# Rounding to fp4 through the exponent bits, and another order of the feed-forward pairs on TensorE

### What does this kernel compute?

```python
_GRID = [0.0, 0.5, 1.0, 1.5, 2.0, 3.0, 4.0, 6.0]
_MID  = [0.25, 0.75, 1.25, 1.75, 2.5, 3.5, 5.0]
def fp4_quant_dequant(x):
    xb = x.reshape(x.shape[:-1] + (x.shape[-1] // 16, 16))
    scale = jnp.maximum(jnp.max(jnp.abs(xb), -1, keepdims=True) / 6.0, 1e-12)
    xn = xb / scale
    idx = jnp.searchsorted(_MID, jnp.abs(xn))
    return (_GRID[idx] * jnp.sign(xn) * scale).reshape(x.shape)
def fp4_linear(x, w):
    return jnp.einsum('bsk,nk->bsn', fp4_quant_dequant(x), fp4_quant_dequant(w))
gate = fp4_linear(x, w_gate)          # 128 -> 352
y = fp4_linear(x, w_up)               # 128 -> 352
out = fp4_linear(silu(gate) * y, w_down)   # 352 -> 128
...
x = x + attention0(layernorm(x)) + feed_forward0(layernorm(x))
x = x + attention1(layernorm(x)) + mixture_of_experts1(layernorm(x))
```

### Which lines change?

The rounding no longer compares the scaled size with the seven midpoints. It scales the signed value, takes its exponent bits with a bitwise and, forms from them a rounder (a power of two times 1.5), adds that and subtracts it again, and multiplies by the block's scale; signs and absolute values are not made any more, so ACT loses its two passes in each pair and two on the whole input. On PE, and to match on ACT, the stages of the pairs are in another order: the gate and up products of pair p + 1 stand between the turn of the hidden tile of pair p - 1 and its down product, and x is turned two pairs ahead.

```diff
@@ -35,6 +35,15 @@
+I32 = mybir.dt.int32
+EXPONENT = 0x7F800000
+ROUNDER = 1.5 * 2 ** 22
+TIES_DOWN = 1.0 - 2.0 ** -22
@@ -119,7 +128,7 @@
         xn = sb("xn", [P, T, D], scope=s1)
         xq = sb("xq", [P, T, D], scope=s1)
         fa = sb("fa", [P, T * D], scope=s1)
-        fsg = sb("fsg", [P, T * D], scope=s1)
+        above_fa = sb("above_fa", [P, T * D], scope=s1)
         fsc = sb("fsc", [P, 2, T * D // BLOCK], scope=s1)
         NW = 6 * P + INNER
         wraw = sb("wraw", [P, NW], scope=s1)
@@ -559,26 +568,24 @@
         def prob_at(j):
             return sum(TB - x for x in range(j)) * P
-        def quantize(dve, c, src, n, a_, acc, sgn, sc, dst, abs_ready, sign_ready):
+        def quantize(dve, c, src, n, y, step, sc, dst, before_last):
             def blocks(x):
                 return x.rearrange("p (n k) -> p n k", k=BLOCK)
+            def spread(x):
+                return x.unsqueeze(2).to_broadcast([P, n, BLOCK])
             scale, inv = sc[:, 0, 0:n], sc[:, 1, 0:n]
             c.link(dve.tensor_reduce(scale, blocks(src), AX, ALU.max, apply_absolute_value=True))
             c.link(dve.tensor_scalar(scale, scale, 1.0 / 6.0, 1e-12, ALU.mult, ALU.max))
             c.link(dve.reciprocal(inv, scale))
-            abs_ready()
-            c.link(dve.tensor_tensor(blocks(a_), blocks(a_), inv.unsqueeze(2).to_broadcast([P, n, BLOCK]), ALU.mult))
-            c.link(dve.tensor_scalar(acc, a_, 5.0, 2.0, ALU.is_gt, ALU.mult))
-            for mid in (3.5, 2.5):
-                c.link(dve.scalar_tensor_tensor(out=acc, in0=a_, scalar=mid, in1=acc, op0=ALU.is_gt, op1=ALU.add))
-            c.link(dve.tensor_scalar(acc, acc, 2.0, None, ALU.mult))
-            for mid in (1.75, 1.25, 0.75, 0.25):
-                c.link(dve.scalar_tensor_tensor(out=acc, in0=a_, scalar=mid, in1=acc, op0=ALU.is_gt, op1=ALU.add))
-            sign_ready()
-            c.link(dve.scalar_tensor_tensor(out=acc, in0=acc, scalar=0.5, in1=sgn, op0=ALU.mult, op1=ALU.mult))
-            return dve.tensor_tensor(blocks(dst), blocks(acc), scale.unsqueeze(2).to_broadcast([P, n, BLOCK]), ALU.mult)
+            c.link(dve.scalar_tensor_tensor(out=blocks(y), in0=blocks(src), scalar=TIES_DOWN, in1=spread(inv), op0=ALU.mult, op1=ALU.mult))
+            c.link(dve.tensor_scalar(step.bitcast(I32), y.bitcast(I32), EXPONENT, None, ALU.bitwise_and))
+            c.link(dve.tensor_scalar(step, step, 1.0, ROUNDER, ALU.max, ALU.mult))
+            c.link(dve.tensor_tensor(y, y, step, ALU.add))
+            c.link(dve.tensor_tensor(y, y, step, ALU.subtract))
+            before_last()
+            return dve.tensor_tensor(blocks(dst), blocks(y), spread(scale), ALU.mult)
@@ -1702,7 +1709,7 @@
             last.then_inc(wt_done, 1)
             pe.wait_ge(wT_done, 3)
-            def gate_up(p):
+            def turn_x(p):
                 if p == 0:
                     pe.wait_ge(xq_done, 1)
@@ -1712,6 +1719,9 @@
                 for y in range(2):
                     last = pe.transpose(bank[0][:, 2 * P + P * y:3 * P + P * y], xq[:, 2 * p + y, :], ident[:, :])
                 last.then_inc(x_turned, 1)
+            def gate_up(p):
                 pe.wait_ge(xT_done, 2 * p + 2)
                 if p:
                     pe.wait_ge(hid_done, p)
@@ -1732,12 +1742,8 @@
                     last = pe.matmul(bank[5][:, at:at + H0], xnT[:, 2 * P * p + P * y:2 * P * p + P * y + P], wgate[:, 0:H0], start=True, stop=True)
                 last.then_inc(g_mm, 1)
-            gate_up(0)
-            gate_logits(0)
-            for p in range(FP):
-                if p + 1 < FP:
-                    gate_up(p + 1)
-                    gate_logits(p + 1)
+            def turn_hidden(p):
                 pe.wait_ge(hq_done, p + 1)
                 pe.wait_ge(hT_done, 2 * p)
                 pe.wait_ge(ffn_added, p)
@@ -1746,12 +1752,31 @@
                         w = min(P, INNER - P * c)
                         last = pe.transpose(bank[6 + y][0:w, P + P * c:2 * P + P * c], hq[:, y, P * c:P * c + w], ident[:, :])
                 last.then_inc(h_turned, 1)
+            def down(p):
                 pe.wait_ge(hT_done, 2 * p + 2)
                 for y in range(2):
                     for c in range(3):
                         w = min(P, INNER - P * c)
                         last = pe.matmul(bank[6 + y][:, 0:D], hqT[0:w, y, c, :], wdT[0:w, c, :], start=(c == 0), stop=(c == 2))
                 last.then_inc(down_done, 1)
+            turn_x(0)
+            gate_up(0)
+            turn_x(1)
+            gate_logits(0)
+            for p in range(FP + 1):
+                if p >= 1:
+                    turn_hidden(p - 1)
+                if p + 1 < FP:
+                    gate_up(p + 1)
+                if p >= 1:
+                    down(p - 1)
+                if p + 2 < FP:
+                    turn_x(p + 2)
+                if p + 1 < FP:
+                    gate_logits(p + 1)
             end_phase(pe)
             pe.wait_ge(bias_in, 16)
             for i in range(T):
@@ -1966,9 +1991,6 @@
         def _(act):
             act.wait_ge(var_done, 1)
             act.activation(stats[:, 0, :], stats[:, 1, :], ACT.Sqrt).then_inc(std_done, 1)
-            act.wait_ge(norm_done, 1)
-            act.activation(fa[:, :], xn[:, :, :].rearrange("p t d -> p (t d)"), ACT.Abs).then_inc(sign_done, 1)
-            act.activation(fsg[:, :], xn[:, :, :].rearrange("p t d -> p (t d)"), ACT.Sign).then_inc(sign_done, 1)
             act.wait_ge(wt_done, 1)
             act.wait_ge(ld1, 112)
             for m in range(2):
@@ -1976,42 +1998,40 @@
             act.copy(wdT[:, 0:2, :], bank[2][:, 0:2 * P].rearrange("p (c d) -> p c d", c=2))
             act.copy(wdT[0:INNER - 2 * P, 2, :], bank[2][0:INNER - 2 * P, 2 * P:3 * P]).then_inc(wT_done, 1)
-            def begin_pair(p):
+            def keep_x(p):
                 act.wait_ge(x_turned, p + 1)
                 act.wait_ge(gu_done, 2 * p)
                 act.copy(xqT[:, :, :].rearrange("p y w -> p (y w)"), bank[0][:, 2 * P:4 * P]).then_inc(xT_done, 1)
                 act.copy(xnT[:, 2 * P * p:2 * P * p + 2 * P], bank[0][:, 0:2 * P]).then_inc(xT_done, 1)
+            def gate(p):
                 act.wait_ge(gu_done, 2 * p + 1)
                 act.wait_ge(hid_done, p)
                 act.activation(silu_g[:, :, :], gate2, ACT.Silu).then_inc(silu_done, 1)
-            def sizes(p):
-                act.wait_ge(hid_done, p + 1)
-                act.wait_ge(hq_done, p)
-                act.activation(fa[:, 0:2 * INNER], hid[:, :, :].rearrange("p y w -> p (y w)"), ACT.Abs).then_inc(hsign_done, 1)
-            def signs(p):
-                act.activation(fsg[:, 0:2 * INNER], hid[:, :, :].rearrange("p y w -> p (y w)"), ACT.Sign).then_inc(hsign_done, 1)
+            def keep_hidden(p):
+                act.wait_ge(h_turned, p + 1)
+                act.wait_ge(down_done, p)
+                act.copy(hqT[:, :, 0:2, :], turn2[:, :, 0:2 * P].rearrange("p y (c w) -> p y c w", c=2)).then_inc(hT_done, 1)
+                act.copy(hqT[0:INNER - 2 * P, :, 2, :], turn2[0:INNER - 2 * P, :, 2 * P:3 * P]).then_inc(hT_done, 1)
             def keep_logits(p):
                 act.wait_ge(g_mm, p + 1)
                 act.copy(gates[:, 2 * P * p:2 * P * p + 2 * P], bank[5][0:5 * H0, 0:2 * P]).then_inc(g_raw, 1)
                 act.copy(sb_tok[:, 2 * p:2 * p + 2, :].rearrange("p t h -> p (t h)"), bank[5][:, 2 * P:2 * P + 2 * H0]).then_inc(g_raw, 1)
-            begin_pair(0)
-            sizes(0)
-            signs(0)
+            keep_x(0)
+            gate(0)
+            keep_x(1)
             keep_logits(0)
-            for p in range(FP):
+            for p in range(FP + 1):
+                if p >= 1:
+                    keep_hidden(p - 1)
                 if p + 1 < FP:
-                    begin_pair(p + 1)
-                    sizes(p + 1)
-                act.wait_ge(h_turned, p + 1)
-                act.wait_ge(down_done, p)
-                act.copy(hqT[:, :, 0:2, :], turn2[:, :, 0:2 * P].rearrange("p y (c w) -> p y c w", c=2)).then_inc(hT_done, 1)
-                act.copy(hqT[0:INNER - 2 * P, :, 2, :], turn2[0:INNER - 2 * P, :, 2 * P:3 * P]).then_inc(hT_done, 1)
+                    gate(p + 1)
+                if p + 2 < FP:
+                    keep_x(p + 2)
                 if p + 1 < FP:
-                    signs(p + 1)
                     keep_logits(p + 1)
                 if p == FP - 2:
                     act.wait_ge(g_raw, 2 * FP)
@@ -2164,26 +2184,17 @@
             layernorm(dve, seq, res, xn, xnT, 0)
             dve.tensor_copy(stats[:, 3, 0:1], stats[:, 2, 0:1]).then_inc(norm_done, 1)
             xf = xn[:, :, :].rearrange("p t d -> p (t d)")
-            quantize(dve, seq, xf, T * D // BLOCK, fa[:, :], fc[:, :], fsg[:, :], fsc,
-                     xq[:, :, :].rearrange("p t d -> p (t d)"),
-                     lambda: dve.wait_ge(sign_done, 1), lambda: dve.wait_ge(sign_done, 2)).then_inc(xq_done, 1)
```

(17 more changed lines are left out.)

### What does the profiler show before the change?

The page is one execution under the profiler, slowest core; times in us unless marked ns, Lnnn a source line. Parts: engine busy times, 40 slices in busy tenths (PEclk is TensorE's granted clock), DMA queues, the critical chain, the costliest instruction groups (busy, mean ns, idle before and its releaser), DMA issues. The chain is left out here.

```text
span 3302.8 us, 74706 instructions
## 1 busy us (share of the span) xinstructions
PE 2799.4 (85%) x27685; PEld 1932.7 (59%) x27685; DVE 2513.2 (76%) x4548; ACT 1627.2 (49%) x3792; POOL 1339.6 (41%) x2151
## 2 busy tenths in 40 slices
PE   0466999675999999999999999999867488888888
PEld 0354444464777777777777777777656372222223
DVE  8898788794787868788687877876577467877775
ACT  1233999684434334443434334344366355555555
POOL 0000223312565655656566565655564504311111
PEclk9887999897999999999999999999889689999999
DMA  1000665686123242232323233133187321111111
GB/s 58 1 0 24 227 237 239 250 267 158 34 75 67 44 86 62 57 68 69 52 67 81 43 77 70 43 73 70 44 279 226 126 55 36 35 24 21 20 28 28
DMA packets 487649, 290.82 MB, mean 88 GB/s; under 512 B 402899, under 2 KB 447507, under 8 KB 478483
## 3 DMA queue, kind: packets, MB, share of 16 engines
q1 hardware_dynamic: 478070, 256.64, 28.8%
q10 hardware_dynamic: 4608, 16.78, 1.6%
q0 software_dynamic: 4608, 12.59, 1.1%
HBM read 155.92 MB, written 129.99 MB: 87 GB/s over the span
## 5 line engine op out<-in xcount | busy, mean ns | idle before, releaser
L2457 DVE TENSOR_REDUCE mx<-banks 128x2 f32<-128x1024 f32 (+3 forms) x384 | 358.2, 956 | 106.5 <-PE banks L1882 84.9
L2148 ACT ACTIVATE probs<-banks 128x1024 f32<-128x1024 f32 (+3 forms) x384 | 306.9, 810 | 246.1 <-PE banks L1904 239.1
L1131 ACT COPY xs<-banks 64x64 f32<-64x64 f32 (+2 forms) x640 | 166.1, 260 | 397.3 <-PE banks L963 394.2
L832 POOL TENSOR_SCALAR xc<-xc,halves 128x64 f32<-128x64 f32 (+1 forms) x256 | 192.3, 751 | 360.9 <-DVE xc L1311 348.3
L1686 POOL TENSOR_SCALAR_AFFINE_SELECT probs<-probs 128x256 f32<-128x256 f32 x256 | 103.7, 407 | 523.9 <-ACT probs L2148 523.7
L963 PE MATMUL banks<-xc,ssm 64*64 64x16 f32 (+2 forms) x5120 | 250.3, 217 | 36.5 <-issue 34.6
L963 PEld LDWEIGHTS banks<-xc,ssm 64*64 64x64 f32 x5120 | 209.8, 135 | 115.8 <-issue 57.0
L1761 PE MATMUL banks<-wproj,xnT 128*128 128x512 f32 x512 | 265.3, 600 | 0.6 <-DVEq L484 0.6
L1311 DVE SCALAR_TENSOR_TENSOR xc<-xc,halves,banks 64x64 f32<-64x64 f32 (+1 forms) x512 | 159.9, 312 | 111.5 <-PE banks L974 105.4
L1121 ACT COPY ssm<-banks 16x64 f32<-16x64 f32 (+2 forms) x896 | 215.9, 241 | 50.8 <-PE banks L935 38.6
L1156 ACT COPY ah<-banks 128x768 f32<-128x768 f32 x128 | 102.2, 798 | 254.8 <-PE banks L995 254.8
(11 more groups left out here) (361 smaller groups left out, 6768.5 us busy)
## 6 DMA issues: line engine op xcount, KB each, us to landing
proj_s<-prj SPq DMA_DIRECT2D x32, 2048.0 KB, 6.8
qkv_t<-proj_s SPq DMA_DIRECT2D x32, 1536.0 KB
ka<-proj_s ACTq DMA_DIRECT2D x32, 512.0 KB, 4.8
mem_s<-o_sb SPq DMA_DIRECT2D x32, 512.0 KB, 2.6
om<-mem_s SPq DMA_DIRECT2D x32, 512.0 KB, 3.9
om<-proj_s SPq DMA_DIRECT2D x32, 512.0 KB, 4.8
nblk_s<-ssa POOLq DMA_DIRECT2D x32, 256.0 KB, 4.6
blk_s<-res SPq DMA_DIRECT2D x16, 512.0 KB, 4.0
```

Of the source, the lines that this page charges most:

```text
L832: pool.tensor_scalar(inverse_of(k, lv + 1)[:, :, w:2 * w], inverse_of(k, lv), halves[:, lv, 1:2], None, ALU.mult).then_inc(half_set, 1)
L1131: last = act.copy(xs[right, k % 2, 0:4 * (SUB << lv)], products(k, lv, out_)[right, :])
L2148: act.activation(probs[:, s % 2, :, at:at + w], slot_of((kind, s, k))[:, :, 0:w], ACT.Exp, scale=D1 ** -0.5).then_inc(b_read, 1)
L2457: dve.tensor_reduce(mx[:, s % 2, c, :, t:t + 1].rearrange("p e a -> p (e a)"), slot_of((kind, s, k))[:, :, 0:w], AX, ALU.max).then_inc(a_r ...
```

### What were the times without the change?

| | before |
|---|---|
| median of 3 runs | 3304.03 us (3299.87 to 3309.81) |
| span of the profiled execution | 3302.8 us |
| PE, DVE, ACT, POOL busy | 2799.4, 2513.2, 1627.2, 1339.6 us |
| DVE busy from 20 to 80 us | 59.16 us |
| DVE busy from 200 to 300 us | 96.05 us |
| PE busy from 200 to 300 us | 67.40 us |
| PE busy from 400 to 500 us | 100.00 us |

### What happened to the run time?

Faster: a run takes 3.1% less time than it did.

The changed kernel took 3200.06 us (median of 4 runs, 3198.55 to 3203.10), the kernel before beside it 3306.92 us (median of 4 runs). The medians differ by 106.9 us. The ratio on record is 0.9686, with a 95% interval of 0.967 to 0.9702, which makes 104 us of 3306.92, within 98.5 to 109.

What follows compares the result with a forecast made beforehand. DVE was taken to bound the feed-forward stage, with PE close behind after the change. Savings of 32.7 us at the start, 58 in the pairs and 1 at the end made 92 us: 3304 - 92 = 3212 us, range 3196 to 3232.

Steps and rivals of the forecast that it cites:

- DVE sets the pace and the barrier passes the gain on: Feed-forward stage: DVE busy 96.05 of 100 us; projections wait for the last addition, so the stage's saving shortens the whole time.
- The start: Ahead of the first pair: five passes less on the input, 22.1 us, and eight on the weights, 10.6 us; 32.7 us.
- The pair: Each feed-forward pair loses five DVE passes, 4.46 us, and goes from 12.18 to 8.3 us; 15 x 3.9 = 58 us.
- end 1: End of the feed-forward stage: the last pair takes as long as before, counted as 1 us saved.
- DVE alone at 7.7 us a pair: Feed-forward pairs with PE at the full clock: 7.7 us a pair, 3203 us in all.
- PE close behind DVE: In the pairs: PE has 8.2 us of work at clock 0.76, close to the 7.7 us DVE alone would allow.
- The new order covers PE's waits: In the pairs: PE's waits for ACT's copies are covered by the new order; with PE's stages exposed, 9.5 us and 3230 us.
- the last pair pays: Stage end: ACT's 3.71 us sigmoid pass stands ahead of the next-to-last pair's copies, so the last pair takes as long as before.
- The rival, a lower clock behind the stage: Stages behind: TensorE at a lower clock gives back the 92 us and 20 more, 3324 us; chance of slower 0.02.

### Why was the prediction right?

The forecast was 3212 us, within 3196 to 3232 us; measured were 3200.06 us. It held, with the time 12 us below the forecast and near the low end of the range. The gain forecast was 92 us; in the stage it was 104.5 us, and the medians differ by 106.9.

**The main cause.** The fp4 rounding on VectorE (DVE) needs five passes over its data fewer (eight on the weights), and from the end of the loads to the barrier behind the feed-forward part VectorE sets the pace, but for a wait of some 10 us ahead of the first pair and the last rounds. With the new rounding alone, the pairs in their old order, the kernel took 3195.46 us, against 3303.20 us for the kernel before, measured beside it, and as little as with both changes; with the new order alone it took 3308.48 us. Four passes put back into each pair, at 892 ns each, cost 58.4 us. ScalarE (ACT) lost its passes for absolute values and signs as well, but they had held up nothing. All waits of DVE in the kernel before, from 100 to 330 us (us in total, times, longest):

```profile
DVE hid L2187 <- PE banks L1720: 10.8, 1, 10.8
...
DVE res L2191 <- PE banks L1753: 5.5, 1, 5.5
...
DVE sb_tok L2212 <- ACT sb_tok L1999: 2.6, 1, 2.6
```

The only one for ACT is for a copy of the gate logits, once.

**DVE sets the pace and the barrier passes the gain on: right.** DVE was busy 96.05 us of 100 in the pairs before and 94.93 after; there it waited for TensorE (PE) in four of the pairs, 0.38 us each, and longer only in the last two. The last addition ended 104.5 us earlier in the profile, and what follows took 2979.7 us before and 2982.9 us after.

**The start, forecast at 32.7 us from the passes saved: 34.9 us.** The input's rounding gave 22.2 us for the forecast 22.1, the weights' 11.6 for 10.6, and 1.0 us more came from the first pair's products on PE, 4.09 us instead of 5.06. That the weights came so close is in part luck, since two errors nearly cancel: a tensor_scalar for their signs, priced at 1.325 us, had taken 4.06 us, and went, while another operation grew by 1.95 us (2.15 instead of 0.20 us, both by the fill described at the end). With only the start changed the kernel took 3272.18 us, 34 us less by the row of the last addition.

**The pair, forecast at 8.3 us: 7.63 us. This term was mis-sized**, by 10 of the 12.5 us that the sum of 92 us (start 32.7, pairs 58, end 1) fell short of the stage's 104.5. The step was to take PE's 8.2 us of work in a pair from the stretch before, at its granted clock of 0.76, as the bound of the new pair. After the change PE's work is 83.39% of 7.63 us = 6.4 us a pair at a granted clock of 0.95. The same matmul of the gate and up products shows it (duration min/median/max); first the kernel before:

```profile
L1720 PE MATMUL banks<-wguT,xqT x128: 458/564/957, 113.7 to 300.5; 128*128 128x352 f32 x128
```

and the kernel after:

```profile
L1730 PE MATMUL banks<-wguT,xqT x128: 459/459/956, 79.8 to 195.5; 128*128 128x352 f32 x128
```

The fastest are alike, the median fell from 564 to 459 ns: PE works denser and is granted the upper of its two levels, 2.4 GHz, most of the time, instead of alternating with 1.2 GHz. With four passes put back into each pair, and PE's work and order left as they were, the pair took 11.24 us and the granted clock was 0.81 again. The prediction named this case, DVE alone at 7.7 us a pair and 3203 us in all, but took it for the less likely. An undisturbed pair takes even less, 7.56 us (hidden products at 137.37 and 144.93 us): from start to start a pass is 0.93 us (88.65 to 89.58 us), not its 0.892 us of duration, so five passes are worth 4.65 us.

**PE close behind DVE: right.** With the gate and up products made twice, 2.6 us of work more, the pair took 8.50 us and PE was busy 97.85 us of 100. Without them PE was idle for 1.3 us in a pair.

**The new order covers PE's waits, and the last pair pays: half right.** The forecast gave the new order a part in reaching the short pair. With the new rounding the old order reaches 7.77 us, with a DVE wait of 0.19 us, so the order is worth 0.14 us x 15 = 2 us there, and costs 4.1 us at the end, since ACT's sigmoids stand ahead of the copies of the next-to-last pair: 19.7 us from the last hidden product to the last addition, against 15.6 in the old order. That the end would save only 1 us (1.4 measured) was foreseen, with its cause; that leaving the order alone would avoid it was not.

**The rival, a lower clock behind the stage: did not occur.** The prediction gave a small chance to a slower kernel, with TensorE at a lower clock in the stages that follow. The granted clock of the whole span went from 0.943 to 0.951, and the stages behind took the same time within 3.2 us.

### What carries over to other kernels?

Count passes over the data of the engine that sets the pace, and price each by a row of the same shape: where DVE alone worked, the rounding of input and weights, this gave 32.7 us for 33.8 measured, with some luck on the weights. For the engine that would be next, don't carry its busy time over from a stretch in which its clock was lowered; make the sum at both clocks, since a denser stretch may get the upper one. And when stages are reordered on one engine, walk the last rounds of the loop on each partner engine: one long operation that now stands ahead of a short copy cost 5.9 us, and moving it gave 3192.87 us; with the weights rounded first as well, so that PE turns them while DVE rounds the input, the kernel took 3189.45 us, and its first hidden product came 10.6 us earlier.

### What did the runs show of the hardware that had not been expected?

The clock goes by stretches within one stage. Slices of 10 us of the kernel after:

```profile
140.00:150.00 10.00, 8.48 (x55) 6.91 (x54) 9.59 (x15) 3.32 (x8) 0.00 (x0) 1.00 0.00 0
150.00:160.00 10.00, 7.16 (x46) 5.71 (x43) 9.62 (x15) 3.81 (x11) 0.00 (x0) 1.00 0.01 2
160.00:170.00 10.00, 9.62 (x46) 7.00 (x47) 9.25 (x15) 3.56 (x9) 0.00 (x0) 0.83 0.00 1
170.00:180.00 10.00, 8.48 (x52) 6.69 (x51) 9.58 (x15) 3.47 (x8) 0.00 (x0) 1.00 0.01 2
```

In every third or fourth slice of the pairs the clock falls to 0.83; in the one shown PE's busy time rises to 9.62 of 10 us and DVE's falls by some 0.35 us. The timeline has DVE waiting for the down product of a pair at 98.08, 136.23, 166.81 and 197.40 us, 0.38 or 0.39 us each, once in each of the four slices at 0.83 and in no other pair but the last two. The old order with the same rounding was granted 1.00 in all slices from 80 to 200 us, although its PE is busy less (78.20 of 100 us); the cause is open.

GpSimd (POOL) fills the bias tile in 3.51 us, and in every kernel measured here a tensor_scalar on DVE that met the fill took until the fill had ended. Timeline of the kernel after:

```profile
63.12 3.51 POOL L1606 MEMSET bias<- 128x4096 bf16 x1 [60.21 <-DVE xq L588]
63.18 1.32 DVE L579 TENSOR_REDUCE fsc<-wraw 128x70 f32<-128x1120 f32 x1
64.54 2.15 DVE L580 TENSOR_SCALAR fsc<-fsc 128x70 f32<-128x70 f32 x1
```

The tensor_reduce beside the fill took its usual 1.32 us; the tensor_scalar on 70 elements took 2.15 us and ended with the fill (66.69 and 66.63 us). Where no fill ran, with the weights rounded first, the same one took 0.20 us, and there the one in the first pair, now beside the fill, took 1.73 us instead of 0.19. Before the change the 1120-element tensor_scalar beside it took 4.06 us, where one of that size took 0.74 us without a fill. The Trainium skill, page "GPSIMD Engine Reference", section "1. Specifications", names contention of GpSimd with VectorE instructions in a 2-port perf mode or with two SBUF inputs; the runs agree for the tensor_scalar. The second kind (two inputs in SBUF) shows the other way round, a few us later, where a short operation on POOL ends 0.1 us after one on DVE that has two such inputs (68.77 and 68.67 us):

```profile
66.88 0.24 POOL L1610 TENSOR_TENSOR bias_r<-bias_p,bias_h 128x32 f32<-128x32 f32 x1
...
67.35 1.32 DVE L582 SCALAR_TENSOR_TENSOR fa<-wraw,fsc 128x1120 f32<-128x1120 f32 x1
67.48 1.29 POOL L1612 TENSOR_TENSOR bias_r<-bias_r,bias_h 128x32 f32<-128x32 f32 x1
```

A POOL operation of the same shape took 0.24 us ahead of it and 1.29 us beside it.
